# Experts of a vision tower: down waits per part and half, row numbers first, expert 0 by halves

## Chip, cores and metric

One core of one Trainium2 chip runs the whole program. The metric is device time in microseconds (us) from the start to the end of an execution. TensorE, VectorE, ScalarE, GpSimd and SyncE (in the profile PE with its weight loads PEld, DVE, ACT, POOL, SP) each run their own list of instructions in order and meet by semaphores. Kernels are compared by the median of executions; a profile shows one execution.

## What is computed

A state space block makes tokens, a second one (Mamba) runs over 8 sequences of 257 tokens of 256 channels, and a mixture of 8 experts with top-2 routing and a capacity of 642 slots per expert ends it. The change is in the last stage alone:

```python
logits = xt @ w_g                       # 2056 tokens, 8 experts
top_v, top_i = jax.lax.top_k(logits, TOP_K)
probs = jax.nn.softmax(full, axis=-1)
exp_batches = jnp.einsum('tec,td->ecd', sec_mask, xt)            # rows of each expert
h = jax.nn.gelu(jnp.einsum('ecd,edf->ecf', exp_batches, c_fc), approximate=False)   # d 256, f 1024
exp_out = jnp.einsum('ecf,efd->ecd', h, c_proj)
out = cb_weight.reshape(T, N_EXP * cap) @ exp_out.reshape(N_EXP * cap, d)
```

## The kernel before, in words

The stages ahead of the experts take the span up to about 810 us and are the same in both kernels. The block "experts" (from L1152) is written out per engine; nothing but this order and the semaphores decides what runs when.

**Routing (VectorE, L1294 to L1394).** Top two experts, ranks within experts, and for each of 17 x 2 token entries a one-hot of its place (`ohp`) and its row number split in two (`rid`). TensorE multiplies these in four quarters (`slots`, L1529) into bank 2: the row number of every slot, from which VectorE makes `far` (L1383) and `idx` (L1384). In the same way `rw`, the combining weights in three bf16 parts, gives `wslot` by way of bank 3. The kernel before prepares the weights (L1370 to L1377: `pw`, `wpb`, `wrest`, `wval`) ahead of `far` and `idx`, and spreads `rw` behind them.

**Numbers in two parts.** Each float32 operand is split into a high part in fp32r (a rounding copy) and a low part (the difference). A product takes three matmuls: high by high, and the two mixed ones (`PARTS`). The tiles are `w1s`, `w2s`, `xes` (rows, transposed), `hts` (hidden, transposed); index 0 is high, 1 is low.

**Per expert e.** 642 slots lie in 6 tiles (m) of 112 (672 with the pad, `PITCH`).
- GpSimd: `w2_round` (high part of w2), `sums` (gathers the 6 tiles of the partial output, L1493), `rows(e+1)` (gathers the 6 tiles of the next expert's rows, L1486, semaphores rows0 for tiles 0 to 2 and rows1 for 3 to 5), `w1_round(e+1)`, `put` (scatters the 6 output tiles, L1499). Ahead of the loop: `w1_round(0)` and `rows(0)`.
- TensorE: `up` makes 16 hidden units (f, h), f one of 8 blocks of 128 hidden channels, h one of two halves of the slots (322 and 320 columns), 6 matmuls each (L1557), into banks 2 to 5 in turn. `down` makes 6 output tiles of 24 matmuls of 256 columns (L1568); after tile 1 and tile 3 it transposes half of the next expert's rows (`rows_in`, 6 transposes each, L1543). Units run f by f, both halves of each.
- ScalarE: for each unit Gelu twice, into `hts` high (L1272, h_high) and into a buffer `ht` of four (L1273, gelu_done), then the high part of the next rows (L1260).
- VectorE: for each unit the low part (L1422, h_split), in between the low part of w2 (L1412), then outputs by the slot weight (L1433), and the low parts of the next rows (L1401) and of w1 (L1407).
- SyncE: loads w1 (L1239) and w2 (L1241), 1 MB each, as soon as the low part of the expert before has been taken.

`down` of the kernel before begins with

```python
pe.wait_ge(w2_split, 2 * (e + 1))
pe.wait_ge(h_split, 16 * (e + 1))
```

and `up(0)` behind `rows_in(0, range(4))`, all four groups of transposes. `wait` with a value of zero or less is left out.

Of the kernel before, what the change touches and what calls it, by code (L numbers as in the profile page):

```python
# [19 lines left out]
ALU = mybir.AluOpType  # L20
# [28 lines left out]
def vit_tower_kernel(nc, x, s4, cls, w_in, dpar, dtw_row, w_xp, w_out, ln_rows, w_g, c_fc, c_proj,  # L49
                     ident_in, tri_in, iota_in, tok_in, out):  # L50
    ctx = ExitStack()
    with ctx:
# [1097 lines left out]
        with stage:  # L1150
# [47 lines left out]
            w2 = sa("w2", [P, FF // P, L])  # L1198
            ht = sa("ht", [P, 4, CAP // 2 + 1])

# [7 lines left out]

            HALVES = [slice(0, CAP // 2 + CAP // 2 % 2), slice(CAP // 2 + CAP // 2 % 2, CAP)]

            PARTS = [(0, 0), (0, 1), (1, 0)]

            (ld_w1, ld_w2, w1_high, w1_split, w2_high, w2_split, x_high, x_split, gelu_done, h_high, h_split, rt_step, blank,
# [15 lines left out]
            def rows_of(e, n):  # L1229
                return slice(e * n, (e + 1) * n) if isinstance(e, int) else bass.ds(e * n, n)  # L1230

            @block.sync
            def _(sp):
                fc, pj = c_fc.rearrange("e l f -> (e l) f"), c_proj.rearrange("e f d -> (e f) d")

                def load(e):

                    wait(sp, w1_split, 2 * e)
                    sp.dma_start(w1[:, :, :], fc[rows_of(e, L), :].rearrange("(j p) f -> p j f", p=P)).then_inc(ld_w1, 16)  # L1239
                    wait(sp, w2_split, 2 * e)  # L1240
                    sp.dma_start(w2[:, :, :], pj[rows_of(e, FF), :].rearrange("(k p) d -> p k d", p=P)).then_inc(ld_w2, 16)  # L1241

                load(0)
                with sp.Fori(1, NE) as e:
                    load(e)
                sp.wait_ge(scattered, 16 * SLOT_M * NE)

            @block.scalar
            def _(act):
                a = nc.scalar.activation  # L1250
                act.wait_ge(ee_in, 1)
                a(ee[:, :], ee[:, :], ACT.Exp).then_inc(ee_ready, 1)

                def rows_high(e):
                    for i in range(4):
                        act.wait_ge(tr_ready, 4 * e + i + 1)
                        if i == 0:
                            wait(act, up_ready, 16 * e)
                        cols = slice(i // 2 * WIDE, (i // 2 + 1) * WIDE)
                        a(xes[:, 0, i % 2, cols], bank[i % 2][:, 0:WIDE], ACT.Copy).then_inc(x_high, 1)  # L1260

                def gelu(e):
                    for f in range(KF):
                        for h in range(2):
                            i = 2 * f + h
                            act.wait_ge(up_ready, 16 * e + i + 1)
                            wait(act, h_split, 16 * e + i - 3)
                            if i == 0:
                                apart(act)
                                wait(act, down_ready, SLOT_M * e)  # L1270
                            n = HALVES[h].stop - HALVES[h].start
                            a(hts[:, 0, f, HALVES[h]], bank[2 + i % 4][:, 0:n], ACT.Gelu).then_inc(h_high, 1)  # L1272
                            a(ht[:, i % 4, 0:n], bank[2 + i % 4][:, 0:n], ACT.Gelu).then_inc(gelu_done, 1)  # L1273
                    if not (isinstance(e, int) and e == NE - 1):
                        rows_high(e + 1)

                rows_high(0)
                gelu(0)
                with act.Fori(1, NE - 1) as e:
                    gelu(e)  # L1280
                gelu(NE - 1)

            @block.vector
            def _(dve):
# [79 lines left out]
                for js in QUARTERS:  # L1364
# [3 lines left out]


                step(v.tensor_tensor(pw[:, :, :], pw[:, :, :], keep[:, :, :], ALU.mult))  # L1370
                wflat = pw[:, :, :].rearrange("p j k -> p (j k)")
# [6 lines left out]
                                     oht[:, :, :].unsqueeze(2).broadcast_to([P, NJ, 3, SLOT_M]), ALU.mult))  # L1378


                dve.wait_ge(rid_done, 1)
                found = bank[2][:, 0:2 * NCOL].rearrange("p (e s m) -> p e s m", e=NE, s=2)
                step(v.tensor_scalar(far[:, :, :], found[:, :, 0, :], -64.0, float(NO_ROW), ALU.mult, ALU.add))  # L1383
                v.tensor_tensor(idx[:, :, :], far[:, :, :], found[:, :, 1, :], ALU.subtract).then_inc(idx_ready, 1)  # L1384

# [28 lines left out]
                def hidden_low(e):  # L1414
                    for f in range(KF):
                        if f in (3, 5):
                            w2_low(e, f // 2 - 1)
                        for h in range(2):
                            i = 2 * f + h
                            dve.wait_ge(gelu_done, 16 * e + i + 1)  # L1420
                            n = HALVES[h].stop - HALVES[h].start
                            v.tensor_tensor(hts[:, 1, f, HALVES[h]], ht[:, i % 4, 0:n], hts[:, 0, f, HALVES[h]], ALU.subtract)\  # L1422
                                .then_inc(h_split, 1)

# [22 lines left out]
                w1_low(0)  # L1447
                rows_low(0)
                expert(0, 0)
# [67 lines left out]
            def _(pe):  # L1517
# [28 lines left out]

                def up(e):
                    pe.wait_ge(w1_split, KL * (e + 1))
                    pe.wait_ge(x_split, 4 * (e + 1))
                    for f in range(KF):  # L1550
                        for h in range(2):
                            i = 2 * f + h
                            wait(pe, gelu_done, 16 * e + i - 3)
                            n = HALVES[h].stop - HALVES[h].start
                            products = [(j, w, x) for w, x in PARTS for j in range(KL)]
                            for step, (j, w, x) in enumerate(products):
                                last = mm(bank[2 + i % 4][:, 0:n], w1s[:, w, j, f * P:(f + 1) * P], xes[:, x, j, HALVES[h]],  # L1557
                                          start=(step == 0), stop=(step == len(products) - 1))
                            last.then_inc(up_ready, 1)
# [15 lines left out]

                rows_in(0, range(4))
                pe.wait_ge(pad_ready, 1)
# [72 lines left out]
```

## Time and profile before

| | us |
|---|---|
| median of 3 runs | 1133.35 (1131.73 to 1133.49) |
| profiled execution, its own time | 1134.34 |
| its span | 1132.5 |
| TensorE busy | 780.5 (69%) |
| VectorE busy | 884.4 (78%) |
| ScalarE busy | 514.0 (45%) |
| GpSimd busy | 686.3 (61%) |

Busy shares cover the whole span, in which the experts take the last 322 us. The span is that of the recorded instructions; the execution's own time is 1.8 us longer. The chain of work that ended last is followed back from the last instruction by what released each step; "issue" in it is time in which the engine waited for nothing that the profile shows. Idle time of an engine stands beside the operation ahead of which it lay, with the releaser that came last. Matmul ends are modelled from a pipelined engine, so starts are the better measure. Some matmul records are missing, which makes counts come out one or two short.

### The profile page before, as it was taken

Reading aid. Unit: us, or ns where it says so; the run is one execution under the profiler, and the core shown is the slowest. Engines: PE = TensorE matmul, PEld = TensorE weight load, DVE = VectorE, ACT = ScalarE, POOL = GpSimd, SP = SyncE. Lnnn points to the kernel's source line nnn. Section 1 sums busy time; section 2 is a strip of 40 time slices with the busy share of each in tenths; the row PEclk is TensorE's granted clock in tenths of the full one; section 3 lists DMA queues with packets and bytes.
Section 4 is the critical chain, followed back from the end, with each engine's and each line's share of the span. In section 5 each row is a group of like instructions: output and inputs, shape, how many; then the busy total and the mean of one; then the engine's idle time right before and its main releaser. Section 6 shows DMA issues by size and latency. Waiting matters only on the chain. (4 is left out here: it accounts for less than half of the span.)

```text
span 1132.5 us, 18970 instructions
## 1 busy us (share of the span) xinstructions
PE 780.5 (69%) x5998; PEld 703.1 (62%) x5998; DVE 884.4 (78%) x1549; ACT 514.0 (45%) x1124; POOL 686.3 (61%) x750
## 2 busy tenths in 40 slices
PE   0423343777878768878686687664238999999997
PEld 0413232656677556766575566653127999999997
DVE  7899821999999999999999999995584654565652
ACT  0100014685585657565766666541005433344431
POOL 4956513566585675866756757662335576776763
PEclk9995565989889889698998999987658999999999
DMA  3000010000000100100001000000212333424220
GB/s 130 6 14 20 20 57 1 29 1 1 23 25 1 47 4 11 38 1 26 23 3 47 1 10 29 1 19 1 93 41 95 101 98 118 131 80 125 95 61 27
DMA packets 36574, 46.85 MB, mean 41 GB/s; under 512 B 14118, under 2 KB 27324, under 8 KB 36226
## 3 DMA queue, kind: packets, MB, share of 16 engines
q1 hardware_dynamic: 29570, 33.07, 9.0%
q0 software_dynamic: 6912, 12.66, 3.7%
q8 instruction: 45, 0.74, 0.3%
q14 instruction: 47, 0.39, 0.1%
HBM read 33.57 MB, written 11.81 MB: 40 GB/s over the span
## 5 line engine op out<-in xcount | busy, mean ns | idle before, releaser
L906 DVE TENSOR_TENSOR_SCAN hs<-da,h,bank 128x256 f32<-128x256 f32 x512 | 339.2, 722 | 11.3 <-PE bank L1017 8.9
L1033 PE MATMUL bank<-ident,hs 128*128 128x128 f32 x1024 | 166.7, 311 | 124.2 <-DVE yt L921 109.9
L1033 PEld LDWEIGHTS bank<-ident,hs 128*128 128x128 f32 x1024 | 132.2, 160 | 156.7 <-DVE hs L906 120.6
L780 ACT ACTIVATE da<-dt,neg_a 128x256 f32<-128x256 f32 x512 | 214.8, 500 | 1.8 <-issue 1.6
L687 POOL TENSOR_SCALAR bx<-dtxt,bc 128x512 f32<-128x512 f32 x256 | 186.2, 746 | 13.5 <-ACT dtxt L861 10.4
L1017 PE MATMUL bank<-ident,bx 128*128 128x128 f32 x1024 | 158.8, 307 | 2.9 <-POOL bx L687 2.9
L1568 PE MATMUL bank<-w2s,hts 128*112 128x256 f32 x1152 | 140.1, 281 | 12.0 <-DVE hts L1422 10.6
L1568 PEld LDWEIGHTS bank<-w2s,hts 128*112 128x112 f32 x1152 | 135.6, 175 | 14.0 <-issue 14.0
L1017 PEld LDWEIGHTS bank<-ident,bx 128*128 128x128 f32 x1024 | 141.3, 163 | 3.9 <-POOL bx L687 3.1
L921 DVE SCALAR_TENSOR_TENSOR yt<-bank,bc,yt 128x512 f32<-128x512 f32 x176 | 123.5, 727 | 2.2 <-PE bank L1033 2.2
L1557 PE MATMUL bank<-xes,w1s 128*128 128x322 f32 (+1 forms) x768 | 117.9, 315 | 1.2 <-DVE xes L1401 1.2
L1557 PEld LDWEIGHTS bank<-xes,w1s 128*128 128x128 f32 x768 | 116.7, 192 | 1.5 <-issue 1.5
L695 POOL TENSOR_TENSOR yp<-yp,cy 128x512 f32<-128x512 f32 x56 | 71.6, 1278 | 50.3 <-ACT cy L799 50.3
L1422 DVE TENSOR_TENSOR hts<-ht,hts 128x322 fp32r<-128x322 f32 (+1 forms) x128 | 75.3, 619 | 31.7 <-ACT ht L1273 31.2
L1433 DVE SCALAR_TENSOR_TENSOR eo<-bank,wslot,acc 112x256 f32<-112x256 f32 x48 | 23.1, 482 | 93.7 <-PE bank L1568 93.7
L799 ACT ACTIVATE cy<-bank,bc 128x512 f32<-128x512 f32 x56 | 38.3, 684 | 119.9 <-PE bank L1033 119.6
L1499 POOL DMA_INDIRECT out<-eo,idx x48 | 50.7, 1057 | 65.8 <-DVE eo L1433 61.2
L1272 ACT ACTIVATE hts<-bank 128x322 fp32r<-128x322 f32 (+1 forms) x128 | 56.5, 441 | 58.0 <-PE bank L1557 43.6
L1486 POOL DMA_INDIRECT xr<-xt_scr,idx x48 | 50.8, 1058 | 33.8 <-issue 32.9
L1493 POOL DMA_INDIRECT acc<-out,idx x48 | 60.3, 1256 | 13.5 <-issue 13.2
L1260 ACT ACTIVATE xes<-bank 128x336 fp32r<-128x336 f32 x32 | 12.9, 450 | 122.1 <-PE bank L1543 121.8
L1067 PE MATMUL bank<-xnt,win 128*128 128x256 f32 x256 | 63.7, 393 | 3.2 <-ACT xin L826 1.8
(243 smaller groups left out, 1273.3 us busy)
## 6 DMA issues: line engine op xcount, KB each, us to landing
w<-in_c_fc SPq DMA_DIRECT2D x8, 1024.0 KB, 5.1
w<-in_c_proj SPq DMA_DIRECT2D x8, 1024.0 KB
k_scr<-k_sb SPq DMA_DIRECT2D x8, 256.0 KB, 2.8
k_in<-k_scr SPq DMA_DIRECT2D x64, 32.0 KB, 2.2
x_res<-xn SPq DMA_DIRECT2D x8, 256.0 KB, 2.3
k_res<-k_in SPq DMA_DIRECT2D x8, 256.0 KB, 2.3
out<-h SPq DMA_DIRECT2D x8, 256.0 KB, 2.4
xt_scr<-xt SPq DMA_DIRECT2D x8, 256.0 KB, 2.3
```

Of the source, the lines that this page charges most:

```text
L687: g_.tensor_scalar(bx[:, n % 4, c, :], dtxt[:, s, c, :], bc[:, s, c, n + 1:n + 2], 1.0, ALU.mult, ALU.mult).then_inc(bx_ready, 1)
L695: g_.tensor_tensor(yp[:, s, :], yp[:, s, :], cy[:, i % 2, :], ALU.add).then_inc(yp_added, 1)
L780: ins = a(da[:, n % 4, k, :], dt[:, s, k, :], ACT.Exp, scale=neg_a[:, k, n:n + 1])
L906: ins = v.tensor_tensor_scan(hs[:, n % 2, k, :], da[:, n % 4, k, :], bank[2 * (n % 2) + k // 2][:, (k % 2) * GT:(k % 2 + 1) * GT], h0[:, k ...
L921: v.scalar_tensor_tensor(yt[:, s, c, :], bank[4 + c][:, :], scale, yt[:, s, c, :], ALU.mult, ALU.add)\
L1017: last = nc.tensor.transpose(b[:, i * GT + c * P:i * GT + (c + 1) * P], bx[:, n % 4, c, k * P:(k + 1) * P], ident[:, :])
L1033: last = nc.tensor.transpose(bank[4 + c][:, k * P:(k + 1) * P], hs[:, n % 2, k, c * P:(c + 1) * P], ident[:, :])
L1067: last = mm(P_BANK[:, i * GT:(i + 1) * GT], win[:, j, cols], xnt[:, j, :], start=(j == 0), stop=(j == KL - 1))
L1422: v.tensor_tensor(hts[:, 1, f, HALVES[h]], ht[:, i % 4, 0:n], hts[:, 0, f, HALVES[h]], ALU.subtract)\
L1493: g.indirect_dma_start(acc[:, m, :], None, out_rows, at(e, m), bounds_check=T - 1, oob_is_err=False).then_inc(acc_in, 16)
L1557: last = mm(bank[2 + i % 4][:, 0:n], w1s[:, w, j, f * P:(f + 1) * P], xes[:, x, j, HALVES[h]], start=(step == 0), stop=(step == len(produc ...
L1568: product = mm(bank[6 + m % 2][0:SLOT_P, 0:L], hts[:, x, f, m * SLOT_P:(m + 1) * SLOT_P], w2s[:, w, f, :], start=(step == 0), stop=(step = ...
```

## The change

- `down` waits for h_high 15 at its start, for h_split 15 ahead of its 17th matmul of tile 0, and for h_split 16 ahead of tile 3. Its products run high by high, low weights by high hidden, high weights by low hidden (`DOWN_PARTS`).
- The halves are 336 and 306 columns, so that tiles 0 to 2 lie wholly in the first half.
- `far` and `idx` come ahead of the preparation of the weights on VectorE, behind the wait for rid_done.
- Expert 0: only the first three tiles' rows are transposed and split ahead of `up(0)`; units run all f of the first half, then all f of the second; the second half's transposes and splits come after unit 4, and unit 8 waits for them.
- SyncE waits for rows1 (all rows of expert 0 gathered) ahead of the load of expert 1's weights.

```diff
-            ht = sa("ht", [P, 4, CAP // 2 + 1])
+            ht = sa("ht", [P, 4, PITCH // 2])
...
-            HALVES = [slice(0, CAP // 2 + CAP // 2 % 2), slice(CAP // 2 + CAP // 2 % 2, CAP)]
+            HALVES = [slice(0, PITCH // 2), slice(PITCH // 2, CAP)]
...
+            DOWN_PARTS = [(0, 0), (1, 0), (0, 1)]
...
+            def hidden_units(e):
+
+                if isinstance(e, int) and e == 0:
+                    return [(f, h) for h in range(2) for f in range(KF)]
+                return [(f, h) for f in range(KF) for h in range(2)]
+            SECOND_ROWS = 5
...
                 load(0)
+                sp.wait_ge(rows1, 48)
                 with sp.Fori(1, NE) as e:
...
+                    for i, (f, h) in enumerate(hidden_units(e)):
+                        if isinstance(e, int) and e == 0 and i == SECOND_ROWS:
+                            rows_high(0, (2, 3))
...
-                rows_high(0)
+                rows_high(0, (0, 1))
...
+                dve.wait_ge(rid_done, 1)
+                found = bank[2][:, 0:2 * NCOL].rearrange("p (e s m) -> p e s m", e=NE, s=2)
+                step(v.tensor_scalar(far[:, :, :], found[:, :, 0, :], -64.0, float(NO_ROW), ALU.mult, ALU.add))
+                v.tensor_tensor(idx[:, :, :], far[:, :, :], found[:, :, 1, :], ALU.subtract).then_inc(idx_ready, 1)
+
                 step(v.tensor_tensor(pw[:, :, :], pw[:, :, :], keep[:, :, :], ALU.mult))
...
-                dve.wait_ge(rid_done, 1)
...
+                        if i in (6, 10):
+                            w2_low(e, i // 4 - 1)
+                        if isinstance(e, int) and e == 0 and i == SECOND_ROWS:
+                            rows_low(0, (2, 3))
...
                 w1_low(0)
-                rows_low(0)
+                rows_low(0, (0, 1))
...
+                    first = isinstance(e, int) and e == 0
                     pe.wait_ge(w1_split, KL * (e + 1))
-                    pe.wait_ge(x_split, 4 * (e + 1))
...
+                    pe.wait_ge(x_split, 4 * e + (2 if first else 4))
+                    for i, (f, h) in enumerate(hidden_units(e)):
+                        if first and i == SECOND_ROWS:
+                            rows_in(0, (2, 3))
+                        if first and i == KF:
+                            pe.wait_ge(x_split, 4)
...
                 def down(e, last=False):
                     pe.wait_ge(w2_split, 2 * (e + 1))
-                    pe.wait_ge(h_split, 16 * (e + 1))
+                    pe.wait_ge(h_high, 16 * e + 15)
                     for m in range(SLOT_M):
                         wait(pe, eo_taken, SLOT_M * e + m - 1)
-                        products = [(f, w, x) for w, x in PARTS for f in range(KF)]
+                        if m == SLOT_M // 2:
+                            pe.wait_ge(h_split, 16 * (e + 1))
+                        products = [(f, w, x) for w, x in DOWN_PARTS for f in range(KF)]
                         for step, (f, w, x) in enumerate(products):
+                            if m == 0 and step == 2 * KF:
+                                pe.wait_ge(h_split, 16 * e + 15)
...
-                rows_in(0, range(4))
+                rows_in(0, (0, 1))
                 pe.wait_ge(pad_ready, 1)
                 up(0)
```

## Rows read from the trace of the kernel before

**Rows 1.** The page's first part: busy time, share and instructions of each engine.
```profile
PE 780.5 (69%) x5998; PEld 703.1 (62%) x5998; DVE 884.4 (78%) x1549; ACT 514.0 (45%) x1124; POOL 686.3 (61%) x750
```

**Rows 2.** The chain that ended last, expert 2's turn: start us, us, what.
```profile
924.71 14.37 PE bank L1557 x96
939.16 0.28 issue
939.44 0.44 ACT ht L1273
939.90 0.50 DVE hts L1422
...
940.53 5.86 PE bank L1568 x48
```

**Rows 3.** Who waited for whom, 810 to 1132.5 us: total us, times, longest.
```profile
PE bank L1568 <- DVE hts L1422: 10.6, 7, 1.8
...
PE bank L1568 <- issue: 1.4, 1, 1.4
```

**Rows 4.** Timeline 832 to 860 us: start us, us, engine, line, operation.
```profile
833.73 0.18 DVE L1370 TENSOR_TENSOR pw<-pw,keep 128x34 f32<-128x34 f32 x1
...
833.87 0.82 PE L1529 MATMUL bank<-rid,ohp 128*128 128x96 bf16 x8 [1.18 <-DVE rid L1360]
...
835.95 0.21 DVE L1383 TENSOR_SCALAR far<-bank 128x48 f32<-128x48 f32 x1
836.19 0.20 DVE L1384 TENSOR_TENSOR idx<-far,bank 128x48 uint32<-128x48 f32 x1
836.31 5.46 DVE L1360 TENSOR_TENSOR rw<-oh,wval 128x1296 bf16<-128x1296 f32 x4
...
839.23 2.13 POOL L1486 DMA_INDIRECT xr<-xt_scr,idx  x1 [0.30 <-issue]
...
839.29 3.68 PE L1529 MATMUL bank<-rw,ohp 128*128 128x144 bf16 x25 [0.16 <-DVE rw L1360]
...
841.67 0.99 POOL L1486 DMA_INDIRECT xr<-xt_scr,idx  x1 [0.30 <-issue]
...
843.73 2.36 DVE L1407 TENSOR_TENSOR w1s<-w,w1s 128x1024 fp32r<-128x1024 f32 x2
...
844.44 1.35 PE L1543 MATMUL bank<-ident,xr 112*128 112x112 f32 x6 [1.48 <-DMA xr<-xt_scr,idx]
...
846.00 0.91 DVE L1401 TENSOR_TENSOR xes<-bank,xes 128x336 fp32r<-128x336 f32 x2
846.12 0.99 POOL L1486 DMA_INDIRECT xr<-xt_scr,idx  x1 [0.31 <-PE bank L1543]
846.26 0.40 SPq L1239 DMA_DIRECT2D w<-in_c_fc  x1
...
851.61 1.35 PE L1543 MATMUL bank<-ident,xr 112*128 112x112 f32 x6 [5.82 <-DMA xr<-xt_scr,idx]
...
854.14 6.13 PE L1557 MATMUL bank<-xes,w1s 128*128 128x322 f32 x28 [1.18 <-DVE xes L1401]
```

**Rows 5.** Windows, TensorE: us, busy (x), granted clock, DMA share, GB/s.
```profile
856.00:858.00 2.00, 2.00 (x9) 0.50 0.20 55
858.00:860.00 2.00, 2.00 (x15) 0.99 0.17 57
```

**Rows 6.** Timeline of experts 2 and 5, and the landing of L1486's gathers, 936 to 948.
```profile
941.56 0.99 POOL L1486 DMA_INDIRECT xr<-xt_scr,idx  x1 [0.30 <-issue]
...
946.22 0.74 PE L1543 MATMUL bank<-ident,xr 112*128 112x112 f32 x6
...
954.01 0.94 POOL L1499 DMA_INDIRECT out<-eo,idx  x1 [0.97 <-DVE eo L1433]
...
1040.34 0.44 ACT L1272 ACTIVATE hts<-bank 128x322 fp32r<-128x322 f32 x1
...
DMA to landing us min/median/max: 2.6/2.7/2.7
```

More of the change, by code:

```diff
@@ L1252, in _, with rows_high @@
                 a(ee[:, :], ee[:, :], ACT.Exp).then_inc(ee_ready, 1)
-                def rows_high(e):
-                    for i in range(4):
+                def rows_high(e, turns=range(4)):
+                    for i in turns:
                         act.wait_ge(tr_ready, 4 * e + i + 1)
@@ L1262, in gelu @@
                 def gelu(e):
[L1263 to L1273, printed above, removed]
+                    for i, (f, h) in enumerate(hidden_units(e)):
+                        if isinstance(e, int) and e == 0 and i == SECOND_ROWS:
+                            rows_high(0, (2, 3))
+                        act.wait_ge(up_ready, 16 * e + i + 1)
+                        wait(act, h_split, 16 * e + i - 3)
+                        if i == 0:
+                            apart(act)
+                            wait(act, down_ready, SLOT_M * e)
+                        n = HALVES[h].stop - HALVES[h].start
+                        a(hts[:, 0, f, HALVES[h]], bank[2 + i % 4][:, 0:n], ACT.Gelu).then_inc(h_high, 1)
+                        a(ht[:, i % 4, 0:n], bank[2 + i % 4][:, 0:n], ACT.Gelu).then_inc(gelu_done, 1)
                     if not (isinstance(e, int) and e == NE - 1):
                         rows_high(e + 1)
-                rows_high(0)
+                rows_high(0, (0, 1))
                 gelu(0)
@@ L1378, in _ @@
                                      oht[:, :, :].unsqueeze(2).broadcast_to([P, NJ, 3, SLOT_M]), ALU.mult))
-                dve.wait_ge(rid_done, 1)
-                found = bank[2][:, 0:2 * NCOL].rearrange("p (e s m) -> p e s m", e=NE, s=2)
-                step(v.tensor_scalar(far[:, :, :], found[:, :, 0, :], -64.0, float(NO_ROW), ALU.mult, ALU.add))
-                v.tensor_tensor(idx[:, :, :], far[:, :, :], found[:, :, 1, :], ALU.subtract).then_inc(idx_ready, 1)
                 for js in QUARTERS:
@@ L1414, in hidden_low @@
                 def hidden_low(e):
[L1415 to L1423, printed above, removed]
+                    for i, (f, h) in enumerate(hidden_units(e)):
[3 more added lines that the diff above has]
+                            rows_low(0, (2, 3))
+                        dve.wait_ge(gelu_done, 16 * e + i + 1)
+                        n = HALVES[h].stop - HALVES[h].start
+                        v.tensor_tensor(hts[:, 1, f, HALVES[h]], ht[:, i % 4, 0:n], hts[:, 0, f, HALVES[h]], ALU.subtract)\
+                            .then_inc(h_split, 1)
                 def outputs(e, s, ms):
@@ L1547, in up @@
                 def up(e):
+                    first = isinstance(e, int) and e == 0
                     pe.wait_ge(w1_split, KL * (e + 1))
-                    pe.wait_ge(x_split, 4 * (e + 1))
[L1550 to L1559, printed above, removed]
+                    pe.wait_ge(x_split, 4 * e + (2 if first else 4))
@@ new lines, in up @@
+                    for i, (f, h) in enumerate(hidden_units(e)):
+                        if first and i == SECOND_ROWS:
+                            rows_in(0, (2, 3))
+                        if first and i == KF:
+                            pe.wait_ge(x_split, 4)
+                        wait(pe, gelu_done, 16 * e + i - 3)
+                        n = HALVES[h].stop - HALVES[h].start
+                        products = [(j, w, x) for w, x in PARTS for j in range(KL)]
+                        for step, (j, w, x) in enumerate(products):
+                            last = mm(bank[2 + i % 4][:, 0:n], w1s[:, w, j, f * P:(f + 1) * P], xes[:, x, j, HALVES[h]],
+                                      start=(step == 0), stop=(step == len(products) - 1))
+                        last.then_inc(up_ready, 1)
```

## The prediction, made before the change was run

> **What bounds the kernel now.** I read the page's shares first: TensorE is busy 69% of the span [rows 1], too mixed a figure to price an edit, as most of the span is a scan stage that the diff does not touch. Next the chain of work that ended last. From 854 us to the end it runs on TensorE: sixteen hidden units (up), six output tiles (down), eight times over. TensorE leaves it at one place per expert [rows 2]: up of expert 2 runs from 924.71 for 14.37 us, and down starts only at 940.53. Between stand ScalarE's last Gelu (939.44, 0.44 us) and VectorE's last subtraction (939.90, 0.50 us). The view of who waited for whom gives the sum of these gaps: 10.6 us in seven waits of L1568 for L1422, the longest 1.8, and 1.4 in one put down to "issue" (expert 7, same place) [rows 3]. So 12.0 us of TensorE idle time are there to be had; six of the seven are (10.6 - 1.8) / 6 = 1.46 each.
>
> The second place is the front of the stage, where neither TensorE nor its clock is up. I read it instruction by instruction [rows 4]: VectorE prepares the weights (833.73 to 835.95), then far and idx (ends 836.39); GpSimd issues six gathers one after another, of which the last starts at 846.12 and lands when TensorE's second group of transposes can start, 851.61; up(0) starts at 854.14. TensorE did nothing between 845.8 and 851.6 although the first three tiles of rows were transposed at 844.44. The clock view [rows 5]: granted 0.50 (1.2 GHz) in 856 to 858 and 0.99 in 858 to 860, so up(0) begins at the lower level and rises about 4 us in.
>
> **The change, part by part.** All sums are made against the profiled execution (1134.34 us, span 1132.5), which is 1.0 us above the median of the runs, 1133.35; what I predict is the median, so the difference is taken off that.
>
> *Down waits for less.* The first matmul of down needs the high parts of units 0 to 14 (h_high 15) instead of all sixteen low parts. The last unit's products take 14.37 / 16 = 0.90 us (0.86 with its new 306 columns), so unit 14 is out of TensorE 0.86 us before up ends; its high part takes ScalarE 0.44 us (as the unit 14 of expert 5 at 1040.34) [rows 6]. It is ready some 0.4 us before it is asked for. The wait for h_split 15 stands behind 16 matmuls, 16 x 5.86 / 48 = 1.95 us into down [rows 2]; the low part of unit 14 ended 0.90 us ahead of the old last one (940.40), at 939.5, where the new need is at 939.1 + 1.95 = 941.0. h_split 16, at 940.4, is asked for only ahead of tile 3. So all eight gaps close: 12.0 us. Order of the parts and number of matmuls do not change. Behind the waiting TensorE instructions stand only down's own matmuls and the transposes of the next expert.
>
> *Price of the waits.* Two waits more per down, 16 in all. An already satisfied wait has no row; the nearest is the 0.12 to 0.14 us between a releaser's end and the next matmul [rows 2, 4], which contains a real release. Bounds 0 and 0.13 each, 0 to 2.1 in all; up has one wait per unit and no idle time in front of its units, so I lie near the lower end: 0.05 each, 0.8 us.
>
> *Halves of 336 and 306 columns instead of 322 and 320.* The sum is 642 both times. If a matmul's time is a constant plus its columns the price is nothing; the row pair 14.37 / 96 = 150 ns for 321 columns and 5.86 / 48 = 122 ns for 256 [rows 2] speaks for that (0.43 ns a column, near the 0.42 that 2.4 GHz gives). If instead 150 ns were a floor set by the 128-column weight load, the long half would pay 15 x 0.42 = 6 ns and the short one would save nothing: 48 x 6 ns = 0.3 us per expert, 2.4 in all. I take 0, and keep 2.4 for the range. The Trainium skill (TensorE: Matmul & The Clock Gate, Back-to-back issue gap) says that in a stream of weight load and matmul the spacing is set by both; by a bound on the load side the sum would be 2.4 us smaller, by its formula per column it would be unchanged. Nothing else here hangs on that.
>
> *idx ahead of the weights.* VectorE must now wait for rid_done. TensorE's last matmuls on rid end at 833.87 + 0.82 = 834.69 [rows 4]; far and idx then take 836.39 - 835.95 = 0.44, so idx stands at 835.2, 1.2 us earlier (not the 2.2 us of the moved block: VectorE idles 0.9 us for TensorE). The moved block takes 835.95 - 833.73 = 2.2 us, and starts with little overlap at 835.1: the rw spreads start at 837.3 instead of 836.31, 1.0 us later. Everything queued behind moves by that: TensorE's slots(rw) from 842.97 to 844.0, w1_low(0) from an end of 843.73 + 2.36 = 846.1 to 847.1. So this edit helps GpSimd by 1.2 us and costs VectorE 1.0.
>
> *First half first.* up(0) starts when w1_low(0) and the low parts of the first two row pieces are done. The first three gathers land 1.2 us earlier, 843.2; TensorE comes out of slots(rw) at 844.0; from the transposes' start to VectorE's first piece passed at most 1.56 us (844.44 to 846.00), so it could be there by 845.6. But VectorE is in w1_low until 847.1 and then needs 0.91 us (846.00 row) and 0.14 to the first matmul: up(0) starts at 848.1. That is 6.0 us ahead of 854.14. VectorE is what is late next there, not the gathers; they have 847.1 - 1.2 - 843.2 = 2.7 us to spare.
>
> The second transposes now lie inside up(0), after unit 4: 0.74 us for six at the higher clock (946.22 row) [rows 6]; I count 0.7 lost. Their rows: last gather starts 846.12 - 1.2 = 844.9; it took 5.5 us to TensorE in the kernel before, beside the 1 MB w1 load issued at 846.26, so 850.4 at the latest. Unit 5's turn comes 5 units into up(0): the first 4 us at half speed give 2 us of work, 5 x 0.90 = 4.5 takes 6.5 us, so 854.6. 4 us of cover. ScalarE and VectorE get two extra copies and subtractions (0.4 and 0.45 us each) there; unit 8 waits for them 3 units later (2.8 us), against about 2.8 us from the end of unit 4 until the last is done. That is close; bounds 0 and 1.5 us, I take 0. The SP wait for rows1 moves the load of expert 1's weights from 846.3 to about 848; the weights are used after up(0), 17 us later. Cost nothing; without that cover 2 us once.
>
> *The clock.* up(0) ran cold for about 4 us [rows 5], and lost 2. TensorE's idle stretch ahead of up(0) becomes shorter (2.7 us where 5.8 and 1.2 stood). I take the same loss; bounds 1 us either way.
>
> *Sum.* 6.0 - 0.7 + 12.0 - 0.8 = 16.5 us. 1133.35 - 16.5 = 1116.9.
>
> **A rule against the change.** The row that matters is 839.23: that gather issue took 2.13 us on GpSimd beside VectorE's rw spreads, where the undisturbed ones take 0.99 [rows 4, 6]. The Trainium skill (SBUF — State Buffer, The "DVE blocks DMA" trap) says that VectorE operations in a two-port mode, casts among them, keep GpSimd from writing descriptors. Moving idx ahead puts the first gathers beside three casts as well. By that rule the first rows come up to 3 x 0.2 us later, which the 2.7 us to spare take: same sum. In the loop it makes a rival, below.
>
> **Rivals.**
> *A, the rows of the next expert are late.* TensorE will ask for the first half of rows(e+1) 1.46 us earlier while GpSimd, which starts its round when the last tile of the expert before is out, keeps its distance to that. The third gather starts at 941.56 and lands 2.7 later, 944.3; the transposes ran at 946.22 and will be asked for at 944.8 [rows 6]. 0.5 us to spare, if the 1 MB weight load beside it does not stretch it. For: tight. Against: the landing already was measured beside that load, and both move together. If each of seven is 0.5 to 1.4 us late: 3.5 to 10 us given back, 1120 to 1127.
> *B, the front gives less.* The gathers, the second half or the table load of Gelu hold up(0), or the clock stays low for longer: 2 to 5 us of the 6.0 are lost, 1119 to 1122.
> *C, the gap stays.* If ScalarE were so far behind that h_high 15 comes after up's end, the gaps shrink from 1.46 to 0.5 only: 12.0 becomes 4.5, 1124. Against it: ScalarE's two operations of 0.44 us fit into TensorE's 0.90 per unit [rows 2, 6].
> *D, slower: GpSimd becomes the bound.* Its way from one expert's end to the third gather of the next is two conversions, six sums gathers and three row gathers. With 0.5 us to spare, it turns the whole kernel slower from 0.5 + 16.5 / 7 = 2.9 us more per expert. Were each of the three row issues to cost 2.13 instead of 0.99 in the new meeting with VectorE, it would be 3.4 more: 7 x (3.4 - 0.5) - 16.5 = +3.8, 1137. Against it: relative to GpSimd nothing on VectorE moves in those stretches except by 1.46 us, the issues there take 0.99 steadily, and GpSimd still waits 0.97 us for tile 3 at 954.01 [rows 6].
>
> **How the numbers follow.** Forecast 72%, A 10%, B 12%, C 3%, D 3%. The predicted time is the forecast's, 1116.9. Its own range: 2.4 less gain by the column floor, 1.3 by the waits, 1.5 and 1 in up(0); 0.8 and 1 more gain by waits and clock, and 1 us each way between medians: 1114 to 1120. The range takes in most of B and the lower part of A: 1113.5 to 1121.5. Measurement here can tell about 0.2% (2.3 us) from no change; faster by more 96%, within 1%, slower 3%.
>
> **What would show it.** In the changed profile: TensorE idle before down's matmuls under 0.2 us per expert; each of experts 1 to 6 taking 1.4 us less from up to up; idx at about 835.2; up(0) starting at 848.1 with VectorE's low parts as its releaser; no wait of the transposes for rows beside the first ones; one stretch of clock 0.50 at the start of up(0). Wrong would be: transposes waiting for a gather in the loop (A), a wait inside up(0) ahead of unit 5 or 8 (B), a wait ahead of matmul 17 of down (C), or an expert that takes longer than before (D).

## The result and the profile after

| | before | after |
|---|---|---|
| median, us | 1133.42 (4 runs) | 1115.01 (4 runs, 1112.47 to 1117.41) |
| ratio | | 0.9836, 95% interval 0.9807 to 0.9864 |
| profiled execution, own time | 1134.34 | 1114.79 |
| its span | 1132.5 | 1113.0 |
| from VectorE's first instruction of the expert stage to the end of the span | 322.03 | 303.22 |

The last line is the measure used from here on, called the stage: the part ahead of it is the same program in both kernels but starts the expert stage anywhere between 807.5 and 815.8 us in the profiles below, which would bury effects of a few us. Each stage is read from one profiled execution, where the whole-run ratios below come from several. Predicted was a gain of 16.5 us; the medians give 18.4 and the stage 18.8.

The page of the changed kernel, its span, its busy line, and the two groups of matmuls of the expert stage (L1583 is down, L1568 is up); the idle time ahead of down, 12.0 us before [rows 3], is gone:

```profile
span 1113.0 us, 18978 instructions
...
PE 776.8 (70%) x5998; PEld 702.4 (63%) x5998; DVE 888.3 (80%) x1549; ACT 512.7 (46%) x1124; POOL 684.9 (62%) x750
...
L1583 PE MATMUL bank<-w2s,hts 128*112 128x256 f32 x1152 | 139.3, 281 | 0.0
...
L1568 PE MATMUL bank<-xes,w1s 128*128 128x306 f32 (+1 forms) x768 | 116.6, 313 | 5.5 <-DVE xes L1409 5.5
```

The chain that ended last, from expert 1's up to expert 2's (start us, us, what), which answers to [rows 2]:

```profile
884.49 14.12 PE bank L1568 x96
898.61 5.63 PE bank L1583 x48
904.24 0.58 PE bank L1551 x6
...
916.60 14.12 PE bank L1568 x96
```

ScalarE and VectorE no longer stand between up and down. From up to up it is 916.60 - 884.49 = 32.11 us. Two rows differ that should not have: up takes 14.12 us where it took 14.37, and the first two tiles of down 5.63 where they took 5.86. The chain cuts the second one short: it counts down from the end of up's last row, and the timeline shows the first matmul of down starting 0.16 us before that end, at 898.45 (start us, us; the third line is the first transposes):

```profile
884.32 14.29 PE L1568 MATMUL bank<-xes,w1s 128*128 128x336 f32 x96
898.45 5.79 PE L1583 MATMUL bank<-w2s,hts 128*112 128x256 f32 x48
904.08 0.74 PE L1551 MATMUL bank<-ident,xr 112*128 112x112 f32 x6
```

The front, as a timeline (columns as in [rows 4]):

```profile
833.19 0.82 PE L1537 MATMUL bank<-rid,ohp 128*128 128x96 bf16 x8 [1.18 <-DVE rid L1369]
...
834.29 0.20 DVE L1382 TENSOR_TENSOR idx<-far,bank 128x48 uint32<-128x48 f32 x1
...
836.64 5.48 DVE L1369 TENSOR_TENSOR rw<-oh,wval 128x1296 bf16<-128x1296 f32 x4
...
843.12 1.05 PE L1551 MATMUL bank<-ident,xr 112*128 112x112 f32 x6
843.33 0.99 POOL L1494 DMA_INDIRECT xr<-xt_scr,idx  x1 [0.30 <-issue]
...
844.08 4.56 DVE L1415 TENSOR_TENSOR w1s<-w,w1s 128x1024 fp32r<-128x1024 f32 x2
844.35 2.08 POOL L1470 TENSOR_SCALAR w2s<-w 128x1024 fp32r<-128x1024 f32 x2
...
848.57 0.91 DVE L1409 TENSOR_TENSOR xes<-bank,xes 128x336 fp32r<-128x336 f32 x2
...
848.82 0.40 SPq L1247 DMA_DIRECT2D w<-in_c_fc  x1
...
849.62 6.83 PE L1568 MATMUL bank<-xes,w1s 128*128 128x336 f32 x30 [5.45 <-DVE xes L1409]
```

From the last matmuls on rid (833.19) to up(0) (849.62) pass 16.43 us; before it was 854.14 - 833.87 = 20.27 [rows 4]. That is 3.84 us won, of 6.0 predicted. VectorE's w1_low(0) takes 4.56 us instead of 2.36, and in the same time GpSimd runs w2_round(0) (L1470), which before came after it. Each is two instructions. Those of w2_round(0) take their usual 1.05 and 1.06 us; of w1_low(0) the second takes 1.21 and the first, which had started 0.27 us ahead of w2_round(0), 3.42 (shortest, median and longest of L1415, in ns):

```profile
L1415 DVE TENSOR_TENSOR w1s<-w,w1s x2: 1212/2318/3423, 844.1 to 847.4; 128x1024 fp32r<-128x1024 f32 x2
```

Who waited for whom in the stage (total us, times, longest): VectorE's output step now waits six times for the gathered sums, and TensorE does not wait for VectorE on that account; in up and down it waits for VectorE once, at up(0) (the 5.5 us of L1568 in the page above):

```profile
DVE eo L1441 <- DMA acc<-out,idx: 16.3, 6, 3.0
```

The windows of TensorE's clock (busy time, granted clock, DMA share, GB/s):

```profile
844.00:846.00 2.00, 0.17 (x2) 1.00 0.08 25
...
848.00:850.00 2.00, 0.38 (x1) 0.50 0.39 74
...
852.00:854.00 2.00, 2.00 (x9) 0.50 1.03 398
854.00:856.00 2.00, 2.00 (x15) 1.00 0.23 64
```

The granted clock stood at 1.00 (2.4 GHz) while TensorE had just finished the first transposes, was back at 0.50 (1.2 GHz) before up(0) began after 5.5 us of idling, and stayed there for the first 4.4 us of up(0), until 854. In the kernel before it was 0.50 in every window from 846 to 858.

### The profile page after: what moved, and what is told of

It reads as the page before. It is cut to its first block and busy times, and to the rows that moved or that the text cites. A ratio compares the mean times of both kernels' runs of the same rounds, so it can differ in the third digit from the quotient of the medians.

```text
span 1113.0 us, 18978 instructions
## 1 busy us (share of the span) xinstructions
PE 776.8 (70%) x5998; PEld 702.4 (63%) x5998; DVE 888.3 (80%) x1549; ACT 512.7 (46%) x1124; POOL 684.9 (62%) x750
## 5 line engine op out<-in xcount | busy, mean ns | idle before, releaser
L1583 PE MATMUL bank<-w2s,hts 128*112 128x256 f32 x1152 | 139.3, 281 | 0.0
L1583 PEld LDWEIGHTS bank<-w2s,hts 128*112 128x112 f32 x1152 | 135.3, 175 | 0.1
L1568 PE MATMUL bank<-xes,w1s 128*128 128x306 f32 (+1 forms) x768 | 116.6, 313 | 5.5 <-DVE xes L1409 5.5
L1568 PEld LDWEIGHTS bank<-xes,w1s 128*128 128x128 f32 x768 | 115.2, 191 | 5.6 <-issue 5.6
L1430 DVE TENSOR_TENSOR hts<-ht,hts 128x336 fp32r<-128x336 f32 (+1 forms) x128 | 75.5, 620 | 29.4 <-ACT ht L1282 28.7
L1281 ACT ACTIVATE hts<-bank 128x336 fp32r<-128x336 f32 (+1 forms) x128 | 56.3, 440 | 57.0 <-PE bank L1568 49.9
L948 DVE SCALAR_TENSOR_TENSOR cv<-xin,par,cv 128x256 f32<-128x256 f32 x96 | 54.2, 605 | 10.2 <-POOL cv L721 9.0
```

## Experiments

### The waits of down

e3 takes the changed kernel and puts down's waits back:

```diff
-                    pe.wait_ge(h_high, 16 * e + 15)
+                    pe.wait_ge(h_split, 16 * (e + 1))
...
-                        if m == SLOT_M // 2:
-                            pe.wait_ge(h_split, 16 * (e + 1))
...
-                            if m == 0 and step == 2 * KF:
-                                pe.wait_ge(h_split, 16 * e + 15)
```

> The changed kernel with down's waits as before (h_split 16 at its start, none behind it), order of products and all else as changed. Theory: the gap of 1.46 us per expert comes back, 8 x 1.46 = 11.7, and with it the 0.24 us by which the first two tiles of down were longer after a stall (5.86 against 5.63), 1.9 in all: 13.6 us slower than the changed kernel, 1128.6. Up stays at 14.12. Rival (the stall costs only its own 1.4 us and the 5.86 has another cause): 1126.5, with 5.63 for the first two tiles behind the stall.

Measured: stage 316.69 against 303.22, 13.47 us slower (ratio to the kernel before 0.9944, 0.9926 to 0.9962). The timeline of e3, expert 1:

```profile
884.10 14.28 PE L1568 MATMUL bank<-xes,w1s 128*128 128x336 f32 x96
899.80 5.86 PE L1579 MATMUL bank<-w2s,hts 128*112 128x256 f32 x48 [1.42 <-DVE hts L1430]
905.51 0.74 PE L1551 MATMUL bank<-ident,xr 112*128 112x112 f32 x6
```

The stall is back, and it costs more than its idle time. From the start of up to the first transposes it is 21.41 us, in the changed kernel 19.76: 1.65 for a stall of 1.42. The size expected (13.6) held to 0.1 us, and the rival's (11.5) is out. But the 0.23 us do not lie in the matmuls behind the stall, as the expectation had it. Counted from starts, about 0.15 lies ahead of the first matmul of down: in the changed kernel that one starts while the row of up's last matmul still runs, and behind a stall it cannot. The other 0.05 to 0.08 us lie in the first tiles, most of it in the gap between the first and the second matmul (202 ns, 142 without the stall).

e7 keeps the waits but takes the products in their old order, with the second wait earlier:

```diff
-            DOWN_PARTS = [(0, 0), (1, 0), (0, 1)]
+            DOWN_PARTS = [(0, 0), (0, 1), (1, 0)]
...
-                            if m == 0 and step == 2 * KF:
+                            if m == 0 and step == KF:
```

> The changed kernel with down's products in the old order (high by high, high weights by low hidden, low weights by high hidden), so that the wait for h_split 15 of tile 0 stands ahead of the 9th matmul, 0.94 us into down, instead of the 17th. The low part of unit 14 was done 0.45 us into down of expert 0. Theory: that is early enough, the new order of the products gives nothing: 303.2 us from the start of the stage, as the changed kernel. Rival (the order is what hides the wait): up to 0.5 us per expert, 4 us slower.

Measured: stage 303.15, ratio 0.9838 (0.9821 to 0.9854), no wait of TensorE inside down. The new order of the products is worth nothing; the split of the one wait into three does it all. The third wait can stand ahead of tile 3 because the halves now part at a tile's edge; that was not undone by itself.

### The halves

Up was 0.25 us shorter per expert, which I had priced at nothing or at a loss. e1 and e2 change the halves alone in the kernel before:

```diff
-HALVES = [slice(0, CAP // 2 + CAP // 2 % 2), slice(CAP // 2 + CAP // 2 % 2, CAP)]
+HALVES = [slice(0, PITCH // 2), slice(PITCH // 2, CAP)]          # e1
+HALVES = [slice(0, 320), slice(320, CAP)]                        # e2
+HALVES = [slice(0, 328), slice(328, CAP)]                        # e11
```

> The kernel before with one edit: the halves are 336 and 306 columns instead of 322 and 320. In the changed kernel up took 14.12 us per expert instead of 14.37, and I had priced the halves at nothing. Theory (column counts or starts of the halves set that): up falls to 14.12 here too, while the gap of 1.4 us ahead of down stays, and the time falls by 8 x 0.25 = 2.0 us. Rival (up was slowed by the stall ahead of down, or by where other engines' work fell): up stays at 14.37 here, no change of the time.

> The kernel before with one edit: the first half has 320 columns and the second 322, so that the second half starts at column 320 (byte 1280) instead of 322 (byte 1288). The counts are the same as before, only swapped. Theory (a start that is not a round byte address costs the matmuls of the second half time): up falls from 14.37 to about 14.12, the time by 2.0 us. Rival (the counts matter, 322 being the bad one): up stays at 14.37 and the time too.

> The kernel before with halves of 328 and 314 columns: the second half starts at column 328, byte 1312, a multiple of 32 but not of 64. Up took 14.37 us with a start at byte 1288 (a multiple of 8 only), 14.16 at 1280 and 14.13 at 1344 (both multiples of 64). Theory (a start on a multiple of 64 bytes is needed): up 14.37. Rival (a multiple of 32 is enough): 14.13. Either way the gap ahead of down stays at 1.4 us.

The chain of e1, one expert's up and the first two tiles of its down:

```profile
1026.73 14.13 PE bank L1557 x96
...
1042.27 5.86 PE bank L1568 x48
```

The same up in e2:

```profile
1023.88 14.16 PE bank L1557 x96
```

And of e11:

```profile
1025.46 14.20 PE bank L1557 x96
```

Up takes 14.13 in e1 and 14.16 in e2, with the stall behind it in place in both. e2 has the column counts of the kernel before, swapped, and parts the halves at byte 1280 of a row instead of 1288. So it is the place of the cut, not the counts and not the stall. Which user of the cut it is stays open: the second half's operand of TensorE starts there, but the first half's ends there, and ScalarE and VectorE write and read the hidden units from there on. By the starts of the single matmuls (mean of experts 1 to 7) a unit of 320 columns takes 900 ns from byte 1288 on (kernel before) and 880 from byte 0 (e2). A unit of 322 columns takes 895 ns from byte 0 on (before) and 888 from byte 1280 (e2). The larger loss, 3.3 ns a matmul, is with the operand that starts at 1288, which speaks for the start; but the first half, which starts at byte 0, loses 1.3 ns a matmul too. e11, with the cut at byte 1312, gives 14.20, which is neither of the two values expected of it: most of the gain, not all. Cuts at multiples of 64 give 14.12 to 14.16, at a multiple of 32 14.20, at a multiple of 8 14.37; where the steps lie, four points can't say. e1 and e11 also change the length of `ht`, so that tiles may lie elsewhere; only e2 leaves all sizes as they were. The stages are 319.78 (e1), 320.35 (e2) and 321.30 (e11) against 322.03; by whole runs none of them can be told from the kernel before (0.9983, 0.9962 to 1.0004; 1.0003, 0.9984 to 1.0021; 1.0004, 0.9991 to 1.0018).

### The front: VectorE beside GpSimd

e4 turns GpSimd's order for expert 0:

```diff
                 for e in range(NE):
-                    w2_round(e)
-                    sums(e)
+                    if e == 0:
+                        sums(e)
+                    w2_round(e)
+                    if e > 0:
+                        sums(e)
```

> The changed kernel with GpSimd's order for expert 0 alone turned: the six gathers of sums(0) ahead of w2_round(0). In the changed kernel w1_low(0) on VectorE took 4.56 us, beside w2_round(0) on GpSimd, where it had taken 2.36 beside gather issues; up(0) waited for VectorE. Theory (two conversions with the same kind of operands on VectorE and GpSimd hold each other up): w1_low(0) falls to about 2.4, up(0) starts 2.2 us earlier against the routing, and the time falls by 2.2 us. Rival (w1_low(0) is slow for another reason, or the gathers then hold it up too): no change. Second rival: w2_round(0) now comes 8 us later and the low part of w2 makes the hidden units wait: given back.

Measured: stage 301.04, 2.18 us below the changed kernel (ratio to the kernel before 0.9807, 0.9762 to 0.9852). Its timeline:

```profile
847.65 2.36 DVE L1415 TENSOR_TENSOR w1s<-w,w1s 128x1024 fp32r<-128x1024 f32 x2
848.18 1.55 POOL L1501 DMA_INDIRECT acc<-out,idx  x1 [0.30 <-issue]
...
850.99 6.33 PE L1571 MATMUL bank<-xes,w1s 128*128 128x336 f32 x30 [3.19 <-DVE xes L1409]
...
855.92 4.01 DVE L1430 TENSOR_TENSOR hts<-ht,hts 128x336 fp32r<-128x336 f32 x4 [0.17 <-ACT ht L1282]
...
856.23 2.08 POOL L1470 TENSOR_SCALAR w2s<-w 128x1024 fp32r<-128x1024 f32 x2
...
860.81 5.34 PEld L1571 LDWEIGHTS bank<-xes,w1s 128*128 128x128 f32 x38 [0.41 <-DVE xes L1409]
```

w1_low(0) is back at 2.36 us beside a gather issue. w2_round(0), at 2.08 us as before, has only moved on to the next subtractions of VectorE: the four low parts beside it take 4.01 us, of which one alone has 2.75 where the others have 0.5. The second half's low parts of the rows come late by that, and unit 8 waits 0.41 us for them (the last line). That is given back, though not in the way of the second rival, and the 2.18 us are what is left. From the rid matmuls to up(0) it is 14.22 us, a gain of 6.05 over the kernel before, where 6.0 had been predicted. The Trainium skill (SBUF — State Buffer, Who interferes with whom) has it that a VectorE instruction with two inputs in SBUF contends with a GpSimd instruction that reads SBUF, and not with one that only writes it. The 4.56 us of w1_low(0) beside w2_round(0), which reads w2 in SBUF, agree; what a gather issue reads no run here shows, and beside one w1_low(0) took 2.36.

### The front: first half first

```diff
-                rows_in(0, (0, 1))
+                rows_in(0, range(4))
...
-                    pe.wait_ge(x_split, 4 * e + (2 if first else 4))
+                    pe.wait_ge(x_split, 4 * (e + 1))
...
-                if isinstance(e, int) and e == 0:
-                    return [(f, h) for h in range(2) for f in range(KF)]
```

> The changed kernel with expert 0's first half first undone: all four groups of transposes and splits ahead of up(0), units f by f. idx ahead of the weights, the load behind rows1 and down's waits stay. Theory (VectorE's w1_low(0) is what up(0) waits for, until 848.6 in the changed kernel, and the last gather had landed about 846 by then): up(0) starts only 0.9 us later, for two more subtractions of 0.45, and saves the 0.58 of the transposes inside it: 0.3 us slower, 303.5 from the start of the stage. Rival (first half first is what won the front): 3 us slower or more.

Measured: stage 305.32, 2.10 us slower than the changed kernel (ratio to the kernel before 0.9855, 0.9839 to 0.9872). A miss in size, though short of the rival. Its timeline says why:

```profile
854.56 0.91 DVE L1404 TENSOR_TENSOR xes<-bank,xes 128x336 fp32r<-128x336 f32 x2
...
855.11 1.38 PE L1544 MATMUL bank<-ident,xr 112*128 112x112 f32 x6 [5.01 <-DVE xes L1404]
...
857.67 15.56 PE L1557 MATMUL bank<-xes,w1s 128*128 128x336 f32 x87 [1.18 <-DVE xes L1404]
```

The second transposes write the same two banks as the first, so they wait for VectorE's first low part (5.01 us, until 855.11), which itself stands behind w1_low(0). I had let them run while VectorE was busy. up(0) starts 18.47 us after the last rid matmuls (857.67 - 839.20), 2.04 later than in the changed kernel, and the 0.58 saved inside it is lost again, as the clock stays at 0.50 until some 5.6 us into it instead of 4.4. So first half first is worth 2.1 us, by taking transposes, ScalarE and VectorE's second round out of the way ahead of up(0), and not by the landing of the rows.

e10 therefore gives the second transposes banks of their own (6 and 7, idle until down), on top of e4, and does them ahead of up(0). ScalarE's and VectorE's part of the second half moves ahead of the first Gelu with them, which the lines below and the expectation leave out:

```diff
+            def rows_bank(e, i):
+                return bank[6 + i % 2] if isinstance(e, int) and e == 0 and i > 1 else bank[i % 2]
...
-                rows_in(0, (0, 1))
+                rows_in(0, range(4))
...
-                        if first and i == SECOND_ROWS:
-                            rows_in(0, (2, 3))
```

> e4 with the second half's transposes in banks 6 and 7 ahead of up(0), and nothing else. Theory (in e4 the second half cost 0.58 us of TensorE inside up(0), and is now done in TensorE's idle stretch ahead of it, if the rows have landed): between 0.6 us faster and no change against e4, 300.4 to 301.0 us from the start of the stage. Rival (the last gather lands after VectorE is through with w1_low(0), and holds up(0)): 0.5 us slower than e4 or more.

Second transposes and up(0) in e10's timeline:

```profile
845.87 0.77 PE L1554 MATMUL bank<-ident,xr 112*128 112x112 f32 x6 [1.40 <-DMA xr<-xt_scr,idx]
847.75 15.73 PE L1569 MATMUL bank<-xes,w1s 128*128 128x336 f32 x96 [1.11 <-DVE xes L1410]
```

Measured: stage 299.89, 1.15 us below e4 and 0.5 beyond the better end expected (ratio 0.9818, 0.9798 to 0.9837). The transposes wait 1.40 us for the rows and are still done before VectorE is. From up(0) to down(0) it is 15.57 us against 16.65 in e4: some 0.58 us are the transposes, 0.41 is the wait of unit 8, which is gone since the second half's low parts no longer stand behind w2_round(0), and under 0.1 is left for the clock, which is 0.50 for the first 3.2 us of up(0) here and 3.3 in e4. By whole runs e10 and e4 can't be told apart.

### The front: clock and VectorE's list

e4 idles for 3.19 us ahead of up(0). Its clock windows:

```profile
848.00:850.00 2.00, 0.00 (x0) 1.00 0.01 0
...
852.00:854.00 2.00, 2.00 (x9) 0.50 0.96 379
```

e5 fills that stretch (on top of e4), e6 moves one of the two subtractions of w1_low(0) (on top of e4):

```diff
+                for _ in range(36):                                            # e5
+                    mm(bank[5][:, 0:3 * NCOL], ohp[:, 0, :], rw[:, 0, :, :].rearrange("p e x -> p (e x)"), start=True, stop=True)
...
+                v.tensor_tensor(w1s[:, 1, 0, :], w1[:, 0, :], w1s[:, 0, 0, :], ALU.subtract).then_inc(w1_split, 1)   # e6
                 dve.wait_ge(rid_done, 1)
```

> e4 (sums(0) ahead of w2_round(0)) with 36 more matmuls of 144 columns on TensorE between the first transposes and up(0), into a bank that unit 3 overwrites. In e4 the granted clock was 1.00 in 848 to 850 us, while TensorE idled for 3.2 us, and 0.50 in 852 to 854, the first ones of up(0). Theory (the clock falls because of that idle stretch): with the stretch filled up(0) runs at 1.00 from its start, down(0) starts 2.0 us earlier against the end of the rid matmuls, and the part from the start of the stage to the end, 301.04 us in e4, is 299.0. Rival (the fillers run at half speed, 140 ns each, 5.0 us, and stand ahead of up(0)): 2 us slower than e4 less what the clock gives, so about the same.

> e4 with the first of the two subtractions of w1_low(0) on VectorE ahead of the wait for rid_done, where it idles 0.9 us for TensorE. Theory (VectorE's list sets up(0), the gathers have time to spare): idx comes 0.3 us later, w1_low(0) ends 0.9 us earlier, up(0) starts 0.9 us earlier: 300.1 us from the start of the stage against 301.04 in e4. Rival (the gathers set it): 0.3 us slower than e4.

Measured: stage 300.89 and 300.62 against 301.04 in e4 (ratios 0.9817, 0.9789 to 0.9844, and 0.9814, 0.9781 to 0.9847). In e5 up(0) did run at 1.00 from its start, and in e6 it started 0.99 us earlier against the rid matmuls, as expected; little of either reached the end, and by whole runs neither can be told from e4. Timeline of e5:

```profile
845.56 2.42 PE L1596 MATMUL bank<-rw,ohp 128*128 128x144 bf16 x36
...
848.79 4.85 PE L1571 MATMUL bank<-xes,w1s 128*128 128x336 f32 x30 [0.81 <-DVE xes L1409]
...
854.24 2.89 DVE L1430 TENSOR_TENSOR hts<-ht,hts 128x336 fp32r<-128x336 f32 x2 [0.18 <-ACT ht L1282]
854.27 2.08 POOL L1470 TENSOR_SCALAR w2s<-w 128x1024 fp32r<-128x1024 f32 x2
...
857.06 0.91 DVE L1409 TENSOR_TENSOR xes<-bank,xes 128x336 fp32r<-128x336 f32 x2
...
858.02 7.00 PE L1571 MATMUL bank<-xes,w1s 128*128 128x306 f32 x48 [1.03 <-DVE xes L1409]
```

TensorE, now faster, waits 1.03 us ahead of unit 8 for the low parts of the second half (857.06), and in e6 0.43. The timeline of e6 shows the same pair in front of them:

```profile
856.75 2.96 DVE L1432 TENSOR_TENSOR hts<-ht,hts 128x336 fp32r<-128x336 f32 x2 [0.39 <-ACT ht L1282]
856.83 2.09 POOL L1472 TENSOR_SCALAR w2s<-w 128x1024 fp32r<-128x1024 f32 x2
```

ScalarE's first Gelus come late behind a table load of 1.28 us, and VectorE's first low parts of the hidden units behind these. But what makes the second low parts of the rows late is w2_round(0) once more: beside it two subtractions take 2.89 us in e5 and 2.96 in e6, where one by itself takes 0.51. In the changed kernel w2_round(0) had run before, beside w1_low(0), so no wait showed there. e5 loses 0.36 us more at expert 1's first transposes (0.15 us of idle time ahead of them, and a chain row of 0.79 instead of 0.58).

e9 puts it all together: e6, the banks of e10 with the second half's splits ahead of the first Gelu, and 24 fillers between the two transposes.

> All that the runs so far point to, for expert 0: sums(0) ahead of w2_round(0), one subtraction of w1_low(0) ahead of the wait for rid_done, 24 filler matmuls between the first and the second transposes, and the second half's transposes in banks 6 and 7 ahead of up(0), with ScalarE's and VectorE's part of them ahead of the first Gelu. e5 and e6 each gained little, since unit 8 then waited 1.03 and 0.43 us for the second half's low parts, which stood on VectorE behind the first low parts of the hidden units. Theory (these two stalls ate the gains of clock and early subtraction): no wait ahead of unit 8, up(0) at clock 1.00: 298.1 us from the start of the stage, 5.1 below the changed kernel. Rival (the rows' landing now sets up(0), or ScalarE's table load stalls unit 4): 300 or more.

The fillers (L1596), the second transposes and up(0) in e9's timeline:

```profile
844.75 1.67 PE L1596 MATMUL bank<-rw,ohp 128*128 128x144 bf16 x24
...
846.49 0.77 PE L1556 MATMUL bank<-ident,xr 112*128 112x112 f32 x6
...
847.22 10.98 PE L1571 MATMUL bank<-xes,w1s 128*128 128x336 f32 x72
```

And its clock windows:

```profile
846.00:848.00 2.00, 1.93 (x18) 1.00 0.14 14
848.00:850.00 2.00, 2.00 (x15) 1.00 0.88 311
```

Measured: median 1108.64, ratio to the kernel before 0.9794 (0.9764 to 0.9825), stage 297.43: 24.6 us below the kernel before and 5.8 below the changed one, 0.7 better than expected. From up(0) to down(0) it is 14.18 us, close to the 14.12 of an up at clock 1.00. w2_round(0) still meets VectorE's low parts (3.11 us for two), but nothing of unit 8 stands behind them. It is the fastest of all kernels run: against the changed one by the stage, while the intervals of the two ratios overlap a little (0.9825 and 0.9807).

## Why the prediction was right, and where it was off

The time lay 1.9 us below the predicted 1116.9 and in the range. That is partly luck: four terms were off and they cancelled in part. By the steps of the sum (in us; measured by the experiment named):

| step | predicted | measured |
|---|---|---|
| start of up(0) | 6.0 | 3.84 (profile after) |
| transposes inside up(0) | -0.7 | -0.58 (chain of the profile after) |
| the gaps ahead of down, with the price of the waits | 12.0 - 0.8 | 13.47 (e3) |
| halves | 0 | 2.25 (stage of e1; 8 x 0.25 = 2.0 by up's rows) |
| sum | 16.5 | 19.0; the stage says 18.81 |

- **Down's gaps.** All eight closed, for the reason given: the high part of unit 14 and the low part behind it are there before they are asked for. The term was mis-sized: I counted the idle time shown, 12.0, and took 0.8 off for the new waits. The new waits cost nothing that shows: the first tiles of down take 5.63 us with them, the later ones, without them, 5.6. And a stall costs some 0.2 us more than its idle time, as it also ends the overlap of one matmul with the next: in e3 13.47 us in all, where 11.8 us of idle time are shown. The prediction also said that the order of the parts does not change; it does (low weights by high hidden come second), and e7 shows that nothing hangs on it.
- **idx earlier.** In the profile after idx ends 1.30 us after the last rid matmuls begin, 2.52 before [rows 4]: 1.2 us earlier, as worked out. VectorE's list behind it moved back by 1.0 (rw starts 3.45 us after that point instead of 2.44), as worked out. And it was VectorE, not the gathers, that held up(0).
- **The step that failed** is "But VectorE is in w1_low until 847.1": I carried over the 2.36 us of w1_low(0) and did not ask what GpSimd would do in the meantime. The gathers are issued earlier and go faster (the last one 10.14 us behind the last rid matmuls, 12.25 before), VectorE comes 1.0 later, and so w2_round(0), which had begun when VectorE was through (847.14 in the timeline before), now falls onto it. 2.2 us lost, shown by e4. The next operation of VectorE in its way paid the same again there, as in e5 and e6. I had weighed exactly this kind of meeting for the gather issues, in the other direction, and not for the conversions.
- **The clock.** TensorE idled for 5.5 us ahead of up(0) and not for 2.7, and up(0) began with 4.4 us at 0.50, 3.9 before: about 0.2 us more lost, within the bounds given.
- **The second half's low parts.** Put down as close (about 2.8 us against 2.8) and taken as 0: no wait showed in the changed kernel, but e4, e5 and e6 wait 0.4, 1.0 and 0.4 us, as soon as w2_round(0) falls on the low parts ahead of these.
- **The halves.** "If a matmul's time is a constant plus its columns the price is nothing": the column law holds, but the place of the cut was left out of it. The floor by weight load that I kept for the range did not show: in e1 a matmul of 336 columns takes 154.2 ns from start to start, one of 306 140.0.
- **The rule against the change.** It did not show: the first three gather issues took 1.25, 1.92 and 1.11 us, before 1.49, 2.13 and 0.99.
- **The gate on SyncE.** It issued at 848.82, right behind w1_low(0), 5.5 us after the last gather was issued (843.33). It delayed nothing and, in this order of things, kept nothing away; that it would help in another was not tried.
- **Rival A** (rows of the next expert late) stayed out, but it is next: the transposes take 0.58 us in the chain, but 0.60 and 0.64 at two experts of the changed kernel, 0.71 at one of e4 and 0.79 at one of e5. B happened in its size (2.2 us) by another mechanism than the ones listed. C and D did not show: the 5.5 us at up(0) are TensorE's only wait ahead of units and tiles, and a gather issue of rows takes 1.09 us in the mean, 1.06 before. That VectorE now waits 16.3 us for the gathered sums says that GpSimd is nearer to being the bound than it was.

## What to carry to other kernels

Split one wait for all operands into waits by what the first products really read; the order of the products needs no care where the late operand is only a unit behind. When a list of one engine moves against another by a microsecond, look at every long operation of both for a new overlap, the ones not mentioned in the diff first: here a conversion pair of 2.08 us on GpSimd, unslowed itself, added 2.0 to 2.2 us to VectorE's two-input subtractions wherever it was put beside them. Moving it is not enough: see what it falls on next, as e4 shows. And cut columns into halves at a round byte address, a multiple of 64 in the fastest runs here.

## What was not expected of the hardware

- Where the columns are cut changes the pace of fp32r matmuls at 1.00 clock: 96 matmuls with the cut at byte 1288 take 14.37 us; at 1312, 14.20; at 1280 or 1344, 14.12 to 14.16. Of the 0.21 us between 1288 and 1280, 0.16 lie in the units behind the cut and 0.06 in those ahead of it.
- A stall of 1.42 us costs 1.65 at an unchanged granted clock, as the matmul behind it does not overlap the one before.
- Beside a conversion pair on GpSimd the whole delay fell on one VectorE subtraction (3.42 us instead of 1.22 in w1_low(0); 2.75, 2.48 and 2.54 instead of 0.5 in e4, e5 and e6). By the profile's starts that one had begun 0.03 to 0.31 us ahead of the conversions, which still took their usual 1.05 to 1.07 us each.
- The granted clock can rise to 1.00 and fall to 0.50 again before the work that needs it: it fell inside the idle stretch in the changed kernel, and up(0) ran its first 4.4 us at 0.50 behind 5.5 us of idling. Behind 3.2 us (e4) it was 3.3 us, and behind 0.8 (e5) up(0) ran at 1.00 throughout. The Trainium skill (TensorE: Matmul & The Clock Gate, Part 1) calls the throttled state the default, which activity releases, and these rows agree. The fillers of e5 and e9, about 70 ns each, keep it released; from e10 to e9 that shortens up(0) to down(0) from 15.57 to 14.18 us.
